# Attention block: row halves in the self values product, rounded terms in the cross output product

### Which function is being tuned?

```python
def reference(x, ctx_512, ...):
    x = x + xattn(layernorm(x), ctx_512, Wq, w_kc_q, w_kc_kv, W_qr, W_kr, Wo)   # cross: 16 heads
    x = x + attn(layernorm(x), q_w, kr_w, down_w, upk_w, upv_w, o_w)            # self: 32 query heads, 8 of keys and values
    x = x + ffn(layernorm(x), w_gate, w_up, w_down)                             # 256 -> 1024 -> 256, silu

# xattn, after rope on the queries and on the contexts (kv_r)
    attn = softmax(einsum('bhsr,bhlr->bhsl', q_r, k_r))
    ctx_c = einsum('bhsl,bld->bhsd', attn, kv_r)
    ctx = einsum('bhsd,hkd->bhsk', ctx_c, w_kc_kv)       # joined over the heads
    return ctx @ Wo.T
# attn, per sequence of 32 rows, causal
    out = softmax(where(causal, q @ k.T / 8, min)) @ v   # joined over the heads
    return out @ o_w.T
```

### What does the change do?

Cross stage: the output product moves from the third step (p = 2) to the fourth (p = 3) and becomes 24 rounded terms. The contexts are split by half tiles (p = 6, and p = 2 of the next tile), the weights `W2` during the first tile. Self stage: the transpose comes two steps after the scores, and the values and the output each one step later; the values product is done as eight matmuls on 64 rows and 64 columns of the array with 128 columns each, in place of four on 128 rows with 256 columns. The transposed weights lie in the bank of the scores.

```diff
-LAG = 5
+LAG = 6
...
-        sm = carve(2, 2 * P)
+        sm = carve(4, 2 * P)
...
-        bd = carve(2, 4, BT * 64)
+        bd = carve(2, 4, 2 * 64)
+        v = [v, carve(2, 512)]
...
-        TRS = ps[:, 4, 0:2 * P]
-        AVS = ps[:, 5, :]
+        TRS = ps[:, 2, 2 * P:4 * P]
+        AVS = ps[:, 4:6, 0:2 * P]
+        AVP = AVS.rearrange("p h (k t) -> p h k t", k=4)
+
+        def halves(c):
+            return c.rearrange("p k (h t) -> p h k t", h=2)
...
+                if p == 2 and has_prev or p == 6 and has_a:
+
+                    h = slice(64, P) if p == 2 else slice(0, 64)
+                    act.wait_ge(cx_evac, 8 * t if p == 2 else n - 2)
+                    at_least(act, op_done, t - 1 if p == 2 else t)
+                    nc.scalar.copy(cxh[:, :, h], ctxT[:, :, h]).then_inc(ctx_hi, 1)
...
+                if 0 < n <= XP:
+
+                    act.wait_ge(w2_lo, n)
+                    nc.scalar.copy(W2H[:, n - 1], w2t).then_inc(w2_put, 1)
+                if 0 <= n < XP:
+
+                    at_least(act, w2_put, n)
+                    nc.scalar.copy(w2t, W2[:, n]).then_inc(w2_hi, 1)
...
-                    if alive(r, 3, cur, prev):
-
-                        if r == 3 and not prev:
+                    if alive(r, 4, cur, prev):
+
+                        if r == 4 and not prev:
                             act.wait_ge(bd_zero, 1)
-                        act.wait_ge(strans_done, n - 2)
-                        at_least(act, sav_done, n - 4)
+                        act.wait_ge(strans_done, n - 3)
+                        if alive(r, 2, cur, prev):
+                            act.wait_ge(smasked, n - 1)
+                        at_least(act, sav_done, n - 5)
                         for b in range(BT):
-                            dst = bd[32 * b:32 * b + 32, 1 - g].rearrange("p k (c b s) -> p k c b s", c=2, b=BT)[:, :, :, b]
+                            dst = bd[32 * b:32 * b + 32, 1 - g].rearrange("p k (c b s) -> p k c b s", c=2, b=2)[:, :, :, b % 2]
...
-                if p == 2 and has_prev:
-
-                    pe.wait_ge(cx_evac, 8 * t)
-                    if t > 1:
-                        pe.wait_ge(lnT_evac, t + NT - 1)
-                    pe.wait_ge(q_ready, 4 * t + 8 if not isinstance(t, int) else min(64, 4 * t + 8))
-                    for pr in range(XP):
-                        nc.tensor.matmul(OPX, ctxT[:, pr], W2[:, pr], start=pr == 0, stop=False)
+                if p == 3 and has_prev:
+
+                    pe.wait_ge(q_ready, min(64, 4 * t + 9))
+                    if t == 1:
+                        pe.wait_ge(w2_lo, XP)
+                        pe.wait_ge(w2_put, XP)
+                    pe.wait_ge(ctx_lo, 2 * t)
+                    product(OPX, [(cxh[:, pr], cxl[:, pr]) for pr in range(XP)],
+                            [(W2H[:, pr], W2L[:, pr]) for pr in range(XP)], last=False)
...
-                if alive(r, 3, cur, prev):
-
-                    pe.wait_ge(sweights_ready, n - 2)
-                    at_least(pe, bd_act, n - 3)
+                if alive(r, 4, cur, prev):
+
+                    pe.wait_ge(sweights_ready, n - 3)
+                    at_least(pe, bd_act, n - 4)
+                    at_least(pe, smasked, min(8 * NF, n - 2))
                     for e in range(2):
-                        last = nc.tensor.transpose(TRS[:, e * P:(e + 1) * P], sm[:, 1 - g, e * P:(e + 1) * P], ident)
+                        last = nc.tensor.transpose(TRS[:, e * P:(e + 1) * P], sm[:, (r + 2) % 4, e * P:(e + 1) * P], ident)
...
                     for k in range(2):
                         for e in range(2):
-                            last = nc.tensor.matmul(AVS[64 * e:64 * e + 64, k * 256:(k + 1) * 256],
-                                                    v[:, a, (2 * wm + k) * 64:(2 * wm + k + 1) * 64],
-                                                    bd[:, g, 2 * e + k], start=True, stop=True)
+                            for h in range(2):
+                                rows = slice(64 * h, 64 * h + 64)
+                                last = nc.tensor.matmul(AVS[64 * e:64 * e + 64, h, k * P:(k + 1) * P],
+                                                        mine[rows, a, (2 * wm + k) * 64:(2 * wm + k + 1) * 64],
+                                                        bd[rows, g, 2 * e + k], start=True, stop=True)
...
+                if p == 2 and has_prev or p == 6 and has_a:
+
+                    h = slice(64, P) if p == 2 else slice(0, 64)
+                    if n == 6:
+                        dve.wait_ge(g_saved, 64)
+                    dve.wait_ge(ctx_hi, 2 * t if p == 2 else 2 * t + 1)
+                    nc.vector.tensor_tensor(cxl[:, :, h], ctxT[:, :, h], cxh[:, :, h], ALU.subtract).then_inc(ctx_lo, 1)
+                if 0 <= n < XP:
+
+                    if n == 0:
+                        dve.wait_ge(fold_evac, NFOLD)
+                        dve.wait_ge(fold_done, NFOLD)
+                    dve.wait_ge(w2_hi, n + 1)
+                    nc.vector.tensor_tensor(W2L[:, n], W2[:, n], w2t, ALU.subtract).then_inc(w2_lo, 1)
```

More of the change, by code:

```diff
@@ L217, in perceiver @@
         u0 = top[0] = U0
+        W2H = rplace(o0 + XP * CH * P, XP, D)
+        W2L = rplace(rf1, XP, D)
+        w2t = rplace(ARENA + 13840, D)
+        cxh = rplace(raw0 + 6144, XP, P)
+        cxl = rplace(U0 + 2048, XP, P)
         sil = carve(2, FT)
         hid = carve(2, FT)
-        bd = carve(2, 4, BT * 64)
+        bd = carve(2, 4, 2 * 64)
+        v = [v, carve(2, 512)]
         gs = place(top[0] - 2048, 4, 2 * D)
@@ L374, in perceiver @@
         op_done = sem("op_done")
+        ctx_hi = sem("ctx_hi")
+        ctx_lo = sem("ctx_lo")
+        w2_hi = sem("w2_hi")
+        w2_lo = sem("w2_lo")
+        w2_put = sem("w2_put")
         op_evac = sem("op_evac")
@@ L538, in _ @@
                 load_rows(m - 1, (m - 1) % 2)
-                if m == 9:
+                if m == 5:
                     load_last(0)
@@ L711, in s_step @@
                 i = r % 2
-                scores = sm[:, i].rearrange("p (g t) -> p g t", g=8)
+                scores = sm[:, r % 4].rearrange("p (g t) -> p g t", g=8)
                 if alive(r, 2, cur, prev):
@@ L911, in s_step @@
                     act.wait_ge(sshifted, n - 1)
[L912 to L917, removed]
+                    nc.scalar.activation(sm[:, r % 4], sm[:, r % 4], ACT.Exp).then_inc(sexp_done, 1)
+                if alive(r, 5, cur, prev):
+                    act.wait_ge(sav_done, n - 4)
+                    at_least(act, sproj_done, n - 5)
+                    nc.scalar.copy(halves(ctxH[:, g]), AVP).then_inc(sctx_evac, 1)
                 if g:
@@ L926, in s_step @@
                     act.wait_ge(v_done, 2 * u + r // 2)
-                    if prev:
-                        act.wait_ge(sav_done, 8 * u - 2 + r // 2)
-                    nc.scalar.copy(v[:, r // 2 - 1], VPS).then_inc(v_evac, 1)
+                    if u > 1:
+                        act.wait_ge(sav_done, 8 * (u - 1))
+                    nc.scalar.copy(v[par][:, r // 2 - 1], VPS).then_inc(v_evac, 1)
                 if cur and not prev and r == 4:
@@ L944, in s_step @@
                         lnF_out(2 * NT + 1 + k, 0, k, k)
-            for p in range(2):
+            for p in range(3):
                 step(NT, p, False, False, True, 0)
@@ L1049, in step @@
                 values = (p >= 2 and has_a) or (p < 2 and has_prev)
+                if p == 2 and has_prev:
+                    pe.wait_ge(ae_ready, t)
                 slot, half = x_item((p + 6) % 8)
@@ L1086, in step @@
                     at_least(pe, q_ready, 4 * t + p // 2 + 7)
-                    if p == 2 and has_prev:
+                    if p == 2 and has_prev and t > 1:
+                        pe.wait_ge(lnT_evac, t + NT - 1)
+                    if p == 4 and has_prev:
                         pe.wait_ge(op_evac, t)
@@ L1202, in s_step @@
                     last.then_inc(sscore_done, 1)
[L1203 to L1207, removed]
+                if alive(r, 5, cur, prev):
+                    wm, a = item(r, 5)
+                    pe.wait_ge(bd_act, n - 4)
+                    at_least(pe, sctx_lo, n - 5)
                     if wm == 0:
                         pe.wait_ge(v_evac, 2 * u + a + 1)
+                    mine = v[par if r >= 5 else 1 - par]
                     for k in range(2):
                         for e in range(2):
-                            last = nc.tensor.matmul(AVS[64 * e:64 * e + 64, k * 256:(k + 1) * 256],
-                                                    v[:, a, (2 * wm + k) * 64:(2 * wm + k + 1) * 64],
-                                                    bd[:, g, 2 * e + k], start=True, stop=True)
+                            for h in range(2):
[3 more added lines that the diff above has]
+                                                        bd[rows, g, 2 * e + k], start=True, stop=True)
                     last.then_inc(sav_done, 1)
```

(42 more changed lines are left out.)

### Where does the old version spend its time?

One profiled execution on the slowest core, in us unless ns is written; L12 is line 12 of the kernel. 1 busy time (PEld: TensorE's weight loads), 2 busy tenths in 40 slices (PEclk: granted clock), 3 DMA queues, 4 the chain that ended last, 5 costly groups with the idle time before them and its releaser, 6 DMA issues.

```text
span 1132.4 us, 26523 instructions
## 1 busy us (share of the span) xinstructions
PE 1076.8 (95%) x9129; PEld 876.0 (77%) x9129; DVE 846.6 (75%) x2160; ACT 575.9 (51%) x1621; POOL 635.2 (56%) x986
## 2 busy tenths in 40 slices
PE   6989899999999999999977899999999999899998
PEld 4766677777777777777656688888888888799998
DVE  5666587777778877777764888888888888666674
ACT  2334355455555554554553576766676767622221
POOL 0227676776768676776874755555545556422221
PEclk8899999999999999999999999999999999999999
DMA  9312211112121112111321100000000000000000
GB/s 329 135 48 63 60 43 48 57 46 59 46 59 50 53 46 60 46 55 50 134 73 69 82 1 1 2 1 2 1 2 1 1 2 1 1 11 15 14 19 20
DMA packets 28513, 51.17 MB, mean 45 GB/s; under 512 B 3432, under 2 KB 17384, under 8 KB 26728
## 3 DMA queue, kind: packets, MB, share of 16 engines
q1 hardware_dynamic: 28392, 49.61, 13.9%
HBM read 46.45 MB, written 3.15 MB: 44 GB/s over the span
## 4 chain that ended last, share of the span: by engine, by line
PE 74%; DVE 9%; ACT 8%; issue 4%; POOL 4%; DMA 1%; DVEq 0%; ACTq 0%; SPq 0%; POOLq 0%
PE ps L970 14%; PE ps L972 11%; PE ps L971 11%; PE ps L1002 6%; PE ps L1067 6%; PE ps L1036 5%; PE ps L1047 5%; PE ps L1090 4%; PE ps L1201 3%; PE ps L1212 2%; ACT words L905 2%; ACT words L893 2%; DVE words L1563 2%; ACT words L889 1%; PE ps L1188 1%
## 5 line engine op out<-in xcount | busy, mean ns | idle before, releaser
L970 PE MATMUL ps<-rounded 128*128 128x256 f32 (+1 forms) x1376 | 415.2, 302 | 7.8 <-DVE words L1442 4.9
L972 PE MATMUL ps<-rounded 128*128 128x256 f32 (+1 forms) x1376 | 392.2, 285 | 0.0
L971 PE MATMUL ps<-rounded 128*128 128x256 f32 (+1 forms) x1376 | 391.8, 285 | 0.0
L970 PEld LDWEIGHTS ps<-rounded 128*128 128x128 f32 x1376 | 260.3, 189 | 76.9 <-issue 64.7
L972 PEld LDWEIGHTS ps<-rounded 128*128 128x128 f32 x1376 | 261.4, 190 | 1.4
L971 PEld LDWEIGHTS ps<-rounded 128*128 128x128 f32 x1376 | 261.5, 190 | 1.4
L621 POOL TENSOR_TENSOR words<-words 128x256 f32<-128x256 f32 (+1 forms) x128 | 128.7, 1005 | 174.6 <-DVE words L1442 174.6
L795 ACT ACTIVATE words<-ps,words 128x257 f32<-128x257 f32 x256 | 119.4, 472 | 155.1 <-DVE words L1420 113.4
L801 ACT COPY words<-ps 128x512 f32<-128x512 f32 x128 | 75.0, 586 | 73.6 <-PE ps L1047 73.6
L905 ACT COPY words<-ps 32x256 f32<-32x256 f32 x256 | 93.0, 363 | 28.9 <-PE ps L1188 26.7
L1420 DVE TENSOR_REDUCE words<-ps 128x2 f32<-128x514 f32 x128 | 87.6, 684 | 22.7 <-PE ps L1002 20.9
(11 more groups left out here) (127 smaller groups left out, 1990.5 us busy)
## 6 DMA issues: line engine op xcount, KB each, us to landing
words<-in_kvT SPq DMA_DIRECT2D x64, 257.0 KB, 2.6
words<-in_pairs SPq DMA_DIRECT2D x8, 1024.0 KB, 6.8
words<-in_kvn SPq DMA_DIRECT2D x64, 128.0 KB, 2.3
words<-in_x SPq DMA_DIRECT2D x2, 1024.0 KB, 9.7
words<-in_qS SPq DMA_DIRECT2D x1, 2048.0 KB, 8.2
words<-in_gu SPq DMA_DIRECT2D x2, 1024.0 KB, 8.9
words<-in_oS SPq DMA_DIRECT2D x1, 2048.0 KB, 8.2
out<-words SPq DMA_DIRECT2D x8, 256.0 KB, 2.1
```

The source lines that it names most:

```text
L970: nc.tensor.matmul(o, wh, xh, start=first and j == 0, stop=False)
L971: nc.tensor.matmul(o, wh, xl, start=False, stop=False)
L972: ins = nc.tensor.matmul(o, wl, xh, start=False, stop=last and j == n - 1)
```

### What were the times without the change?

| what | before |
| --- | --- |
| TensorE matmuls busy | 1076.8 us, 95% |
| VectorE, GpSimd, ScalarE busy | 846.6, 635.2, 575.9 us |
| from 300 to 560 us (cross): TensorE, VectorE, ScalarE busy | 259.35, 202.47, 133.31 us |
| from 700 to 800 us (self): the same | 98.54, 82.16, 69.44 us |
| L1036, cross output product | 58.1 us busy in 256 passes |
| L1212, self values product | 67.8 us busy in 512 passes |
| L1188, transpose of the weights in self | 25.1 us busy in 128 |
| L905, spreading of the weights | 93.0 us busy in 256 copies |
| L1549, mask of the scores | 26.9 us busy in 64, mean 421 ns |

### What did the forecast say?

TensorE was taken to pace the cross stage, and a loop through ScalarE's spreading the self-stage pairs without projection. 9.4 - 3 + 7 - 5 - 1.5 gave about 7 us, say 10 with a relieved wait: 1124 us, range 1107 to 1135.

### Did it help?

Slower: a run takes 1.4% more time than it did.

The changed kernel takes 1148.14 us (median of four runs, 1147.51 to 1153.8) against 1134.88 us before: a ratio of 1.0137, 95% interval 1.0108 to 1.0167. It is slower; 1124 us had been forecast. The profiled execution took 1147.61 us.

What follows compares the result with a forecast made beforehand.

Steps and rivals of the forecast that it cites:

- the saving in the output product: Cross stage, TensorE: 24 rounded terms take about 2.86 us against 3.45, 0.59 less per tile, 9.4 us over 16 tiles.
- the price of the contexts' split: Cross stage: casts and subtractions fall mostly into waiting time; 2 us given back, including first-tile weights, and 1 at the end.
- the estimate of the duration: Cross stage: two ScalarE casts and two VectorE subtractions per tile take roughly 0.6 us each.
- the loop: Self stage, pairs without values projection: 10.77 us loop through ScalarE's spreading; its wait for the mask adds 0.3, 5 us over 16.
- one gain: Self stage, 16 pairs with the values projection, taken as TensorE-bound: cheaper values product gives 0.45 us each, or 7 us.
- The longer lag: Self stage: the longer lag costs another 1.5 us at the end.
- The way to the other side: Lengthened loop paces all 32 pairs and the contexts' split stalls cross-stage exponentials: 1141 us; chance of slower 0.12.

### Why was the prediction wrong?

**The main cause.** The change takes 1.0137 times as long because making the rounded low parts put VectorE's subtractions on the path of the cross stage. From its first scores to its last that stage took 505.5 us before and 519.6 after, 14.1 more, of 13.4 for the whole profiled span. The self part alone, with the cross stage as before, measured 1.0018 of the time before (0.9995 to 1.0042).

**What was right: the saving in the output product.** A tile's 24 terms at 0.12 us were to save 0.59 us against full-precision passes of 3.45 us. In the tiles that TensorE paces, the two steps concerned became 0.56 us shorter.

**The step that failed: the price of the contexts' split.** The prediction let two casts and two subtractions per tile fall "mostly into time in which these engines wait", and gave back 2 us, and 1 us at the end of the stage. Measured, 25 us were given back, in three places:

- Tile 0, where the weights are split: 5.5 us (26.71 to 32.25). With VectorE's subtraction replaced by a copy on ScalarE the tile took 26.70 us. The subtraction of 128x256 took 0.5 to 1.5 us, and the maxima that the exponentials wait for stand behind it. Tile 1 after it went from 33.55 to 32.33 us in the same run.
- Tiles 2 to 13: 10.0 us (12 x 0.56 saved, 393.0 us in place of 389.7). With the subtraction at p = 6 cut to one of 64 columns the tiles took 387.0 us, so 6.0 us are the doing of the other 63. The one column still took 1.18 us in the tiles by turns where it stood beside a 1.31 us instruction of GpSimd, and 3.6 of the other 4 us lie in the two steps (p = 7 and the next p = 0) behind it there. That it waits there too is read from the trace; no run left it out.
- Tiles 14 and 15: 9.9 us (50.6 to 60.5). VectorE's list has two subtractions of the next stage's weights, 3.08 us, ahead of the contexts'. In the kernel before they ran while TensorE was busy with the output product and what follows it; now TensorE waited 4.11 us for what stands behind them, and its terms then ran at the 1.2 GHz level (granted clock 0.50), 5.1 us for 24 in place of 2.9. With the contexts' subtraction put first, and nothing else changed, the two tiles took 52.0 us and the kernel 1142.32 us, 1.0060 of before.

Tile 1 became 4.5 us shorter: TensorE had waited there 4.3 us for a transfer, which the change issues earlier and the prediction did not look at. No run moved that load alone.

**Why the estimate of the duration failed.** The subtraction was priced at roughly 0.6 us, and it takes 0.67 where it does not wait for GpSimd. At p = 6 it took 1.12 to 1.69 us up to tile 13, and GpSimd's addition beside it 1.18 in place of 0.72: whichever began first finished, and the other waited. The time is waiting and not work: cut to one column, 128x8, it still took 1.18 us, and ended with GpSimd's instruction. VectorE's rope products, which read one input from PSUM, keep their 0.42 us beside GpSimd (one of 0.41 us began 0.13 us ahead of a GpSimd addition of 1.28, the next two took 0.43 and 0.42 under it). The Trainium skill, page "SBUF — State Buffer", section "Who interferes with whom", says that a VectorE instruction with two SBUF inputs contends with a GpSimd instruction that reads SBUF, and that the order of issue decides which one blocks; this trace agrees, with the 1.69 us that end 0.55 us behind GpSimd's. Busy shares did not show it: from 300 to 560 us VectorE had been busy 202 of 260 us, but much of its idle time lay while TensorE ran the output product (one stretch of 2.49 us in tile 7), not at p = 6.

**The self stage: the loop was right, one gain was too large.** The prediction found a loop through scores, mask, exponential, keys and ScalarE's spreading, and that the spreading's new wait for the mask would lengthen it by 0.3 us. Pairs of steps without the values projection went from 10.77 to 11.13 us. Pairs with it were to gain 0.45 us each, 7 us in all, as TensorE-bound, but went from 11.58 to 11.43, a third of that: the product fell as expected, 0.87 to 0.60 us, and then TensorE waited for ScalarE's copy of the projected values, which stands behind the same spreading. With the spreading put at the end of the even steps these pairs took 11.04 us, the others 10.85 to 10.92, and the self scores 350.6 us in place of 358.4, against 356.8 before the change. The longer lag was priced at 1.5 us at the end; from the last scores to the end the change took 2.0 us more, and the self part alone 3.0.

**Do the causes add up?** With the contexts' subtraction first and the spreading last, all work kept, the kernel took 1136.51 us, 1.0026 of before (1.0004 to 1.0048): in the traces 8.5 and 7.8 us were to be had from the two orders one by one, 7.0 and 7.4 were had together. Its cross scores still span 7.1 us more than before the change (tile 0, tiles 2 to 13, and 2.9 us in tiles 14 and 15, less the gain in tile 1), its self scores 5.8 less.

**The way to the other side.** The prediction had named stalled exponentials in the cross stage with the lengthened loop, at 1141 us and a small chance. Both happened: exponentials stalled in tile 0 and tiles 2 to 13, and ScalarE's spreading came to pace both kinds of pairs, one kind 0.36 us longer than before, the other still 0.15 shorter. One of the two largest pieces of the loss is not in it: the order of VectorE's list in the last two tiles was in the code and was not read there.

### What carries over to other kernels?

When a matmul is made cheaper by splitting its operands, price the split on the engine that makes the low parts, in its own list: what stands before the subtraction, what stands behind it, and whether GpSimd works on SBUF at that time. An engine's mean idle share says nothing of one step. A tail that other work had filled (here weights for the next stage, under a long product) has to be ordered anew when the product moves.

### What did the runs show of the hardware?

Full-precision products of a 128x128 tile with 256 columns follow each other every 0.43 us (3.45 for eight), rounded terms every 0.12 us. The values product took 0.87 us as eight passes on halves of the array with 256 columns each, and 0.60 us as sixteen on quarters with 128: if twice as many ran at once, that gave 0.69 of the time (0.60 / 0.87), not half.

A VectorE subtraction with both inputs in SBUF took 1.69 us for 128x512 and 1.18 us for 128x8 behind the same GpSimd instruction of 1.3 us, and 0.67 us for 128x512 where it did not wait. In the first two cases it waited until GpSimd's instruction ended, whatever its own size.

After a wait of 1.74 us in the same place, tile 14's terms ran at the full clock in one kernel (granted 1.00 over the product) and at half of it for 16 of 24 terms in another. The wait just before does not decide it alone; what else does was not tried.
